# A hybrid kernel on one core: attention a reordered so that products are used half a step later, and the causal mask of attention b's maxima moved from TensorE to VectorE

## The chip, the cores and the metric

The kernel runs on one core of a Trainium2 chip. The metric is the device time of one execution in microseconds (us). One execution was profiled; its instructions are recorded engine by engine: PE is TensorE (PEld its weight loads), DVE is VectorE, ACT is ScalarE, POOL is GpSimd, SP is SyncE, which here only starts transfers.

## The reference

The input x is 8 batches of 512 tokens of 128 features, in float32. Four layers follow, each added to x after a layer norm:

```python
x = x + attn_a(layernorm(x))   # its own norm; kt_v = k^T v per head; softmax(kt_v); q @ that; @ w_out
x = x + ffn(layernorm(x))      # 8 experts, the 2 best per token, gelu, then a norm of its own
x = x + attn_b(layernorm(x))   # 16 heads of size 8, causal softmax(q k^T), @ v, @ Wo
x = x + ffn(layernorm(x))
```

In attention b every head has a 512 x 512 matrix of logits whose upper triangle is masked by a large negative number.

## The kernel before

The five engines run programs of their own, each in the order in which its code is written, and meet through semaphores. The program has these stages: **attention a** (a loop over `A_STEPS`, 12 steps for 8 batches), a table of expert tiles and **the experts** of the first layer (39 tiles of 256 tokens), **attention b** (a loop over `B_STEPS`, one step a head, 128 heads), the experts of the second layer, and a last combination.

Attention a is pipelined over batches. In step i the engines work on batch i (norm `la`, products k, v and q: `kv_q`, lines L1203 and L1208), on batch i-1 (`ktv` L1214, its softmax `ktv_max`, `softmax_exp` and `ktv_soft`, `lin` L1222, `lin_out` L1229 and L1230, `x1_sum` L842), on batch i-2 (norm `l1` into `H`, `turn` of H, `router`, `router_1`) and on batch i-3 (`router_2`, `rank`, `slots`). What counts is how these stand to one another on each engine. On DVE a step of before runs from `ktv_max(i-1)` by the norms, `router_2` and `ktv_soft(i-1)` to `kv_bias(i)`, `x1_sum(i-1)`, `router_1(i-2)` and, at the top of the next step, the `l1` statistics. On PE it is `ktv(i-1)`, `lin(i-1)`, `turn`, `rank`, `lin_out(i-1)`, `turn` of H, `kv_q(i)`, `router(i-2)`.

POOL computes the inverse square roots of the norms (`rstd`, L351), fills constants in between (`setup_...`; `pad_rows` L438, `k_alone` L450, `V` L451), and sends each batch's rows to their experts by 8 indirect transfers (`scatter(i-4)`, L361). The experts wait for all 64 of them.

SP asks for the rows of x (`load_x`), two batches ahead into a ring of two buffers, and for `fill`, which writes 1056 KB pad rows into DRAM, twice per batch.

In attention b a step is one head. PE computes the head's logits with the queries on the partitions in three units (`logits`, L1323; 512 columns, 384 + 128 columns, 256 columns) into two PSUM banks in turn, and adds the mask to the diagonal blocks of a unit by one more product, identity times `later` in bf16 (L1327). DVE takes the maximum of each row by four `TENSOR_REDUCE` a head (`maxima`, L1051). Six heads later PE computes the logits again, transposed (`pairs`, L1338, with a mask of its own in L1342); ACT takes the exponential. Every fourth head PE multiplies four heads' exponentials by V (`values`, L1353, 32 matmuls). PE may write a bank again only when DVE has taken the maxima that lie in it (`max_done`).

## Time and profile before

| | us |
|---|---|
| three runs, median | 1100.69 (1099.6 to 1100.83) |
| the profiled execution, its own time | 1096.38 |
| its span, first to last instruction | 1094.6 |
| attention a until the experts start | about 190 |
| attention b | about 489 (377 to 866) |

The profiled execution took 1.8 us more than its span, and 4.3 us less than the median. Busy times in the page are sums over a whole engine; the mean granted clock of TensorE was 0.888 of full speed over the span.

### The profile page before, as it was taken

The page shows a single profiled execution, that of the slowest core. Times are in us where ns is not written, and L with a number is a line of the kernel's source. Part 1 is how long each engine was busy: PE and PEld are TensorE (multiplying, and loading weights), DVE is VectorE, ACT ScalarE, POOL GpSimd, SP SyncE. Part 2 cuts the span into 40 slices and gives each one's busy share as a digit, 9 for nine tenths or more (in the row PEclk, how much of TensorE's full clock was granted, in tenths as well). Part 3 has the DMA queues.
Part 4 walks back from the last instruction along what each step waited for, and adds up shares of the span by engine and source line. Part 5 has one row for each costly group of instructions (what it writes and reads, how often), then busy time and mean ns, then how long its engine had stood idle before and what let it go on. Part 6 is the DMA issues. An engine that isn't in the chain of part 4 may idle for free.

```text
span 1094.6 us, 18673 instructions
## 1 busy us (share of the span) xinstructions
PE 840.1 (77%) x5870; PEld 648.6 (59%) x5870; DVE 612.5 (56%) x2294; ACT 422.9 (39%) x908; POOL 410.3 (37%) x415
## 2 busy tenths in 40 slices
PE   3566750999994499998989898989998359999800
PEld 2444530899994256665656565665665249999800
DVE  2666552232222387778796978787865413322276
ACT  2222310444441135545545454545555124444312
POOL 3636656475553110104031131304020428555545
PEclk9758765999997579999999999999999769999955
DMA  3937503676673342415234161515250057767452
GB/s 102 294 99 234 191 30 118 185 236 233 224 230 113 131 131 87 148 68 158 97 103 153 39 196 39 177 59 165 68 181 1 27 166 229 239 227 226 153 158 77
DMA packets 113825, 158.53 MB, mean 145 GB/s; under 512 B 12672, under 2 KB 84352, under 8 KB 113728
## 3 DMA queue, kind: packets, MB, share of 16 engines
q1 hardware_dynamic: 93408, 92.27, 26.8%
q10 hardware_dynamic: 11232, 46.17, 13.6%
q0 software_dynamic: 9088, 18.89, 4.9%
q8 instruction: 49, 0.80, 0.3%
q14 instruction: 48, 0.39, 0.1%
HBM read 84.83 MB, written 72.45 MB: 144 GB/s over the span
## 4 chain that ended last, share of the span: by engine, by line
PE 58%; DVE 26%; issue 4%; DMA 4%; POOL 4%; ACT 1%; SPq 1%; ACTq 0%; DVEq 0%; POOLq 0%
PE bank L1287 13%; PE bank L1278 13%; DVE hmax L1051 8%; PE bank L1353 7%; PE bank L1323 6%; PE bank L1338 4%; POOL xg L361 3%; PE bank L1195 3%; PE bank L1327 2%; DVE arena L1015 2%; PE bank L1269 2%; DVE z L999 2%; DVE l_st L789 2%; PE bank L1342 1%; PE bank L1306 1%
## 5 line engine op out<-in xcount | busy, mean ns | idle before, releaser
L651 ACT ACTIVATE arena<-bank 128x512 f32<-128x512 f32 (+1 forms) x392 | 200.2, 528 | 199.9 <-PE bank L1342 153.4
L1051 DVE TENSOR_REDUCE hmax<-bank 128x1 f32<-128x512 f32 (+3 forms) x512 | 221.2, 483 | 87.8 <-PE bank L1327 82.0
L1323 PE MATMUL bank<-k_alone,q_stack 128*128 128x512 f32 (+3 forms) x512 | 176.8, 388 | 40.0 <-DVE hmax L1051 27.2
L651 ACT ACTIVATE yl<-bank,arena 128x256 f32<-128x256 f32 x312 | 122.9, 475 | 159.6 <-PE bank L1278 159.5
L1338 PE MATMUL bank<-q_stack,k_alone 128*128 128x512 f32 (+3 forms) x512 | 169.1, 371 | 2.3 <-ACT arena L651 2.3
L361 POOL DMA_INDIRECT xg<-H,slot x128 | 124.8, 975 | 91.5 <-DVE slot L895 55.4
L1287 PEld LDWEIGHTS bank<-arena,yl 128*128 128x128 f32 x1248 | 151.3, 192 | 3.9
L1287 PE MATMUL bank<-arena,yl 128*128 128x128 f32 x1248 | 151.6, 275 | 0.0
L1278 PE MATMUL bank<-arena 128*128 128x256 f32 x624 | 150.6, 385 | 0.0
L370 POOL DMA_INDIRECT yg<-z,dest x104 | 99.9, 960 | 108.2 <-DVE dest L969 88.1
L1323 PEld LDWEIGHTS bank<-k_alone,q_stack 128*128 128x128 f32 x512 | 92.2, 201 | 60.8 <-DVE hmax L1051 44.0
L1278 PEld LDWEIGHTS bank<-arena 128*128 128x128 f32 x624 | 114.7, 194 | 12.8
L1327 PE MATMUL bank<-ident_b,later 128*128 128x128 bf16 (+1 forms) x384 | 97.6, 254 | 0.0
L975 DVE TENSOR_TENSOR z<-bank,arena 128x256 f32<-128x256 f32 x52 | 22.1, 425 | 132.0 <-PE bank L1287 132.0
L1342 PE MATMUL bank<-later,ident_b 128*128 128x128 bf16 (+1 forms) x384 | 95.5, 249 | 0.0
L351 POOL TENSOR_TENSOR l_rs<-l_ve,minus_half 128x4 f32<-128x4 f32 x24 | 25.1, 1045 | 181.9 <-DVE l_ve L795 181.7
L1338 PEld LDWEIGHTS bank<-q_stack,k_alone 128*128 128x128 f32 x512 | 90.9, 198 | 3.8 <-issue 3.0
L351 POOL TENSOR_TENSOR z_rs<-z_ve,minus_half 128x4 f32<-128x4 f32 x16 | 17.0, 1060 | 195.0 <-DVE z_ve L795 195.0
L1353 PE MATMUL bank<-arena,V 128*32 128x512 f32 (+3 forms) x1024 | 75.5, 435 | 0.6 <-ACT arena L651 0.6
L1269 PE MATMUL bank<-ident,arena 128*128 128x128 f32 x156 | 31.0, 282 | 46.8 <-DMA arena<-xg 46.8
L370 POOL DMA_INDIRECT yg<-arena,dest x52 | 49.9, 960 | 39.2 <-DVE dest L969 27.9
L1327 PEld LDWEIGHTS bank<-ident_b,later 128*128 128x128 bf16 x384 | 37.9, 99 | 31.9 <-issue 16.3
(184 smaller groups left out, 1067.5 us busy)
## 6 DMA issues: line engine op xcount, KB each, us to landing
arena<-in_experts ACTq DMA_DIRECT2D x78, 578.0 KB
xg<-pad_rows SPq DMA_DIRECT2D x34, 1056.0 KB, 8.2
arena<-xg SPq DMA_DIRECT2D x78, 132.0 KB
q_stack<-q_rows SPq DMA_DIRECT2D x32, 256.0 KB, 2.6
k_alone<-k_rows SPq DMA_DIRECT2D x128, 64.0 KB, 2.3
yl<-yg SPq DMA_DIRECT2D x24, 256.0 KB, 4.9
k_rows<-parts SPq DMA_DIRECT2D x24, 256.0 KB, 2.6
q_rows<-parts SPq DMA_DIRECT2D x24, 256.0 KB, 2.2
```

The costliest lines, as they stand in the source:

```text
L361: nc.gpsimd.indirect_dma_start(xgs[n // B][:, :], bass.IndirectOffsetOnAxis(slot[:, n % 2, t, c:c + 1], 0), H[:, b, t, :], None,).then_inc ...
L370: nc.gpsimd.indirect_dma_start(yg[:, :], bass.IndirectOffsetOnAxis(dest[k][:, c:c + 1], 0), y_[k][:, c, :], None,).then_inc(S[f"y_scattere ...
L651: return nc.scalar.activation(out_, in_, fn, **kw).then_inc(S[name], 1)
L1051: nc.vector.tensor_reduce(hmax[:, p, j, qt:qt + 1], src[:, c:c + (qt + 1) * P], AX.X, ALU.max).then_inc(S["max_done"], 1)
L1269: ins = nc.tensor.transpose(bank[4 + n % 2][:, c * P:(c + 1) * P], xs[k][:, c, 0:P], ident[:, :])
L1278: nc.tensor.matmul(bank[f][:, 0:TS], w_cur[k][:, f * P:(f + 1) * P], xT[n % 2], start=True, stop=True).then_inc(S["up"], 1)
L1287: ins = nc.tensor.matmul(bank[6 + n % 2][:, c * P:(c + 1) * P], g_[n % 2][:, f, c * P:(c + 1) * P], w_cur[k][:, F + f * P:F + (f + 1) * P] ...
L1323: nc.tensor.matmul(to[:, c0:c0 + (qt + 1) * P], q_stack[:, n % RK, qt * P:(qt + 1) * P], k_alone[:, n % RK, h % 4, 0:(qt + 1) * P], start= ...
L1327: nc.tensor.matmul(to[:, c0:c0 + len(qts) * P], later[:, :], ident_b[:, None, :].to_broadcast([P, len(qts), P]), start=False, stop=True, s ...
L1338: nc.tensor.matmul(to[:, c0:c0 + L - kt * P], k_alone[:, n % RK, h % 4, kt * P:(kt + 1) * P], q_stack[:, n % RK, kt * P:L], start=kt == kt ...
L1342: nc.tensor.matmul(tri, ident_b[:, :], later[:, None, :].to_broadcast([P, len(kts), P]), start=False, stop=True, skip_group_check=True).th ...
L1353: ins = nc.tensor.matmul(PV[j * HS:(j + 1) * HS, kt * P:L], V[:, b % 2, kt, 4 * g + j, :], probs(4 * n + j, a, a + L - kt * P), start=kt = ...
```

## The change

Two things are changed. **In attention a** the code of a step is put in another order on four engines: `x1_sum` and the `l1` statistics of batch i-2 and `kv_bias` of batch i-1 now open DVE's step i, `router_1` runs a step later, and on PE `lin` and `lin_out` stand behind `kv_q`. POOL clears `k_alone` first of all, then the pad rows behind the first `rstd`; it fills attention b's constants in step 1 instead of 2, and a batch's 8 scatters are no longer split around `rstd("la")`. SP asks for x of batches 2 and 3 ahead of all fills, and from then on four batches ahead. **In attention b** the mask product behind `logits` (L1327) is gone: 128 heads with 3 of them. Instead DVE's `TENSOR_REDUCE` becomes a `tensor_tensor_reduce`, which adds a mask tile from SBUF to the logits, writes the sum as bf16 to a scratch tile of two buffers and gives the row's maximum as its accumulator.

```diff
+            setup_keys()
             rstd("la", 0)
+            setup_planes()
...
+            for n in range(2, 4):
+                load_x(n)
             sp.wait_ge(S["pool_const"], made["planes"])
             for n in range(B):
                 fill(0, n)
-                if n + 2 < B:
-                    load_x(n + 2)
+                if n + 4 < B:
+                    load_x(n + 4)
...
                     for qt, c in Q_UNIT[u].items():
-                        nc.vector.tensor_reduce(hmax[:, p, j, qt:qt + 1], src[:, c:c + (qt + 1) * P], AX.X, ALU.max
-                                                ).then_inc(S["max_done"], 1)
+                        m = (qt + 1) * P
+                        if at("max_done", h, done[0]) > 1:
+                            ve.wait_ge(S["max_done"], at("max_done", h, done[0]) - 1)
+                        nc.vector.tensor_tensor_reduce(
+                            out=masked[:, done[0] % 2, 0:m], in0=src[:, c:c + m], in1=mask[:, L - m:L], scale=1.0,
+                            scalar=NEG, op0=ALU.add, op1=ALU.max, accum_out=hmax[:, p, j, qt:qt + 1]
+                        ).then_inc(S["max_done"], 1)
...
             for i in A_STEPS:
                 if 0 <= i - 2 < B:
+                    x1_sum(i - 2)
+                    ve.wait_ge(S["x1_done"], at("x1_done", i - 2, 1))
                     stats("l1", X[:, i - 2, :, :], i - 2, 1e-5)
+                if 0 <= i - 1 < B:
+                    kv_bias(i - 1)
+                if 0 <= i - 3 < B:
...
+                    router_1(i - 3, bank[7])
+                if i < B:
+                    residual_terms(i)
+                    wait(ve, "xn_turned", i - 2, 1)
+                    norm("la", nrm[i % 2], x0[i % 2], i)
...
-                c0 = Q_UNIT[u][qts[0]] + qts[0] * P
-                nc.tensor.matmul(to[:, c0:c0 + len(qts) * P], later[:, :],
-                                 ident_b[:, None, :].to_broadcast([P, len(qts), P]), start=False, stop=True,
-                                 skip_group_check=True).then_inc(S["logit_mm"], 1)
```

**PE in a step of attention a.** The rows of a step before, from `ktv` (L1214) to `router` (L1237):

```order
L1214 MATMUL bank<-arena 128x128 x4
L1222 MATMUL bank<-arena 128x512
L1195 MATMUL bank<-ident,arena 128x128 x4
L1247 MATMUL bank<-picks,before 128x32
...
L1254 MATMUL bank<-so_far,ones_b 128x32
L1229 MATMUL bank<-wout,arena 128x128 x4
L1230 MATMUL bank<-bout,ones_f 128x512
L1195 MATMUL bank<-ident,H 128x128 x4
L1203 MATMUL bank<-wqkv,arena 128x256 x4
L1208 MATMUL bank<-arena,wqkv 128x512
L1237 MATMUL bank<-wr,hT 128x8 x4
```

And now (L1228 is `ktv`, L1217 and L1222 `kv_q`, L1236 `lin`, L1251 `router`, L1243 and L1244 `lin_out`):

```order
L1228 MATMUL bank<-arena 128x128 x4
L1209 MATMUL bank<-ident,arena 128x128 x4
L1209 MATMUL bank<-ident,H 128x128 x4
L1217 MATMUL bank<-wqkv,arena 128x256 x4
L1222 MATMUL bank<-arena,wqkv 128x512
L1261 MATMUL bank<-picks,before 128x32
...
L1268 MATMUL bank<-so_far,ones_b 128x32
L1236 MATMUL bank<-arena 128x512
L1251 MATMUL bank<-wr,hT 128x8 x4
L1243 MATMUL bank<-wout,arena 128x128 x4
L1244 MATMUL bank<-bout,ones_f 128x512
```

`lin` and `lin_out` moved from the front of the step to its end, behind both transposes and `kv_q`; `ktv` keeps its place.

**POOL at the program's start.** Before, the two first `rstd` (L351) stood side by side, ahead of every large fill:

```order
L415 MEMSET ones_f 128x128
L351 TENSOR_TENSOR la_rs<-la_ve,minus_half 128x8 x2
L340 IOTA expert_id 128x64
L340 IOTA region 128x8
L421 MEMSET H 128x32x4
```

And now:

```order
L417 MEMSET ones_f 128x128
L447 MEMSET k_alone 128x8192
L353 TENSOR_TENSOR la_rs<-la_ve,minus_half 128x8
L440 MEMSET pad_rows 128x3168
L342 IOTA pad_rows 128x24
L442 MEMSET oT 128x512
L443 MEMSET oT 128x512
L353 TENSOR_TENSOR la_rs<-la_ve,minus_half 128x8
```

The key ring's fill stands ahead of the first `rstd`, and three fills stand between the first and the second.

**DVE in attention b.** Four maxima and what follows them at the end of a group of heads, before:

```order
L1051 TENSOR_REDUCE hmax<-bank 128x1 x4
L1059 CAST spread<-hmax 128x16
```

And now, where each maximum is two instructions, the pass and a read of the accumulator:

```order
L1063 ISA masked,hmax<-bank,mask 128x512
L1063 ISA hmax 128x1
L1063 ISA masked,hmax<-bank,mask 128x384
L1063 ISA hmax 128x1
L1063 ISA masked,hmax<-bank,mask 128x128
L1063 ISA hmax 128x1
L1063 ISA masked,hmax<-bank,mask 128x256
L1063 ISA hmax 128x1
L1074 CAST spread<-hmax 128x16
```

Four instructions a head became eight.

## Rows read from the trace of the kernel before

**Rows 1.** Two stages: busy time by engine, granted clock, DMA.

```profile
core 0: us, PE busy (x) PEld busy (x) DVE busy (x) ACT busy (x) POOL busy (x), PEclk, DMA share, GB/s
0.00:190.00 190.00, 98.64 (x409) 67.72 (x409) 97.01 (x525) 39.64 (x89) 105.67 (x117) 0.73 0.49 153
...
377.00:866.00 489.00, 438.71 (x3409) 299.49 (x3409) 367.93 (x1225) 240.81 (x467) 94.95 (x92) 0.97 0.34 109
```

**Rows 2.** Timeline of POOL, end of attention a: start us, duration us.

```profile
140.69 1.04 POOL L351 TENSOR_TENSOR l_rs<-l_ve,minus_half 128x4 f32<-128x4 f32 x1 [5.66 <-DVE l_ve L795]
...
156.23 1.04 POOL L351 TENSOR_TENSOR l_rs<-l_ve,minus_half 128x4 f32<-128x4 f32 x1 [4.43 <-DVE l_ve L795]
...
186.74 0.96 POOL L361 DMA_INDIRECT xg<-H,slot  x1 [0.30 <-issue]
```

**Rows 3.** Timeline of one step of attention a, DVE and PE.

```profile
103.48 0.69 DVE L842 TENSOR_TENSOR X<-bank,arena 128x512 f32<-128x512 f32 x1
...
105.74 0.86 DVE L789 BATCH_NORM_STATS2 l_st<-X 128x6 f32<-128x128 f32 x4
...
107.80 1.11 DVE L805 TENSOR_SCALAR arena<-arena,la_mv,la_rs 128x128 f32<-128x128 f32 x4
...
110.31 2.08 PE L1222 MATMUL bank<-arena 128*128 128x512 f32 x2 [4.64 <-DVE arena L819]
...
115.18 1.12 PE L1230 MATMUL bank<-bout,ones_f 1*128 1x512 f32 x2
...
116.72 1.89 PE L1203 MATMUL bank<-wqkv,arena 128*128 128x256 f32 x8
...
118.45 1.02 PE L1208 MATMUL bank<-arena,wqkv 128*128 128x512 f32 x2
...
120.07 0.69 DVE L842 TENSOR_TENSOR X<-bank,arena 128x512 f32<-128x512 f32 x1
```

**Rows 4.** Two single microseconds of that step; granted clock behind POOL's figures.

```profile
108.00:109.00 1.00, 0.00 (x0) 0.00 (x0) 1.00 (x6) 0.27 (x2) 0.89 (x2) 0.63 1.08 328
...
115.00:116.00 1.00, 1.00 (x4) 0.29 (x2) 0.00 (x0) 0.23 (x1) 0.81 (x2) 0.95 1.07 334
```

**Rows 5.** Timeline of the first steps: a wait for x, and fills on POOL.

```profile
11.54 0.17 DVE L825 TENSOR_SCALAR grow<-la_rs 128x4 f32<-128x4 f32 x1 [1.85 <-POOL la_rs L351]
...
18.07 2.74 POOL L438 MEMSET pad_rows<- 128x3168 f32 x1
...
31.41 0.87 DVE L789 BATCH_NORM_STATS2 la_st<-arena 128x6 f32<-128x128 f32 x4 [7.88 <-DMA arena<-in_x]
...
51.67 3.51 POOL L451 MEMSET V<- 128x4096 f32 x1
...
52.20 3.00 DVE L795 TENSOR_SCALAR l_ve<-l_mv 128x4 f32<-128x4 f32 x1
```

**Rows 6.** Groups by form in attention b: busy us, mean ns, idle before.

```profile
L1051 DVE TENSOR_REDUCE hmax<-bank 128x1 f32<-128x512 f32 x128 | 87.8, 686 | 82.3 <-PE bank L1327 81.7
...
L1323 PE MATMUL bank<-k_alone,q_stack 128*128 128x256 f32 x128 | 49.3, 386 | 31.8 <-DVE hmax L1051 27.2 <-ACT arena L651 3.8
```

**Rows 7.** Timeline of DVE: two neighbours in attention b, one in attention a.

```profile
518.46 0.69 DVE L1067 TENSOR_TENSOR q_stack<-q_stack,bank 128x512 fp32r<-128x512 f32 x1 [1.56 <-PE bank L1195]
519.06 1.68 DVE L1051 TENSOR_REDUCE hmax<-bank 128x1 f32<-128x512 f32 x4
...
49.29 0.08 DVE L857 MATCH_VALUE_LOAD topi<-top,lg 128x8 f32 x1
```

**Rows 8.** Timeline of PE in attention b: first product of three heads, and one pair.

```profile
497.23 0.50 PE L1323 MATMUL bank<-k_alone,q_stack 128*128 128x512 f32 x1
...
512.05 0.50 PE L1323 MATMUL bank<-k_alone,q_stack 128*128 128x512 f32 x1
...
518.18 0.48 PE L1323 MATMUL bank<-k_alone,q_stack 128*128 128x512 f32 x1
...
518.54 0.48 PE L1338 MATMUL bank<-q_stack,k_alone 128*128 128x512 f32 x1
```

More of the change, by code:

```diff
@@ L358, in scatter @@
                 gp.wait_ge(S[f"filled{b % 2}"], at(f"filled{b % 2}", n // 2, 32))
-                for t in ts:
+                for t in range(T):
                     for c in range(2):
@@ L1102, in _ @@
                     ktv_max(i - 1)
[L1103 to L1106 removed]
+                if 0 <= i - 2 < B:
+                    if i == 2:
+                        ve.wait_ge(S["pool_const"], made["router"])
+                    norm("l1", H[:, i - 2, :, 0:D], X[:, i - 2, :, :], i - 2)
                 if 0 <= i - 3 < B:
[L1108 to L1109 removed]
                     router_2(i - 3)
@@ L1382, in _ @@
                     turn(nrm[i % 2], 0, "xn_turned", i, ("xn_ready", i, 1))
-                if 0 <= i - 3 < B:
-                    if i == 3:
-                        pe.wait_ge(S["pool_const"], made["router"])
-                    rank(i - 3, 4)
-                if 0 <= i - 1 < B:
-                    lin_out(i - 1)
                 if 0 <= i - 2 < B:
@@ L1393, in _ @@
                     kv_q(i)
+                if 0 <= i - 3 < B:
+                    rank(i - 3, 4)
+                if 0 <= i - 1 < B:
+                    lin(i - 1)
                 if 0 <= i - 2 < B:
-                    router(i - 2, 4)
+                    router(i - 2, 7)
+                if 0 <= i - 1 < B:
+                    lin_out(i - 1)
             counts(0)
```

63 lines of the change are left out of this document (26 added, 37 removed).

## Prediction, on record before the changed kernel ran

> **What bounds the kernel now.** I read the table of stages first [rows 1]. In attention a no engine is busy for more than 106 of 190 us, and TensorE's clock is at 0.73: engines wait for one another. In attention b PE is busy 439 of 489 us and DVE 368, so PE leads and DVE is close. The other stages are not touched.
>
> Then the timeline of one step of attention a [rows 3]. `x1_sum` starts at 103.48 and the next at 120.07: a step is 16.6 us. From 103.48 to 110.3 DVE works and PE stands idle at the end of it for 4.6 us, since `lin` (L1222) waits for `ktv_soft`; from 110.31 until behind 118.45 PE works and DVE mostly waits. The two take turns. The idle time has a second price: the granted clock falls to half (1.2 GHz) within it and is back at 2.4 GHz only near 115.0, some 4.7 us into PE's stretch [rows 4]. `lin` takes 2.08 us at half speed; L1230, of the same columns, takes 1.12 at full speed [rows 3].
>
> The stage does not end with DVE or PE, though, but with POOL's transfers [rows 2]: the `rstd` of batch 6 starts at 140.69, that of batch 7 at 156.23, and from there 24 scatters run back to back until 187.7. So the stage ends 31.5 us behind `rstd("l1", 7)`, and what the new order is worth is read at that instruction.
>
> In attention b [rows 6] PE waits 31.8 us ahead of the 256-column unit, mostly for DVE's maxima, and DVE waits 82.3 us ahead of the 512-column maxima, for PE: those are the heads with `values`, where PE has other work and only two banks of logits are ahead. A group of four heads, such as 497.23 to 512.05 [rows 8], is 14.8 us.
>
> **Attention a, the step.** I follow the new order from `x1_sum(i-2)` round to the next. On DVE: `x1_sum` and `router_1` 2.26 (103.48 to 105.74), `l1` statistics, `ktv_max` and the residual terms 2.06 (to 107.80), `kv_bias` 1.25 (two of `x1_sum`'s form, 0.6 to 0.7 each), the two norms 1.1 each: 7.7 us [rows 3]. Then PE, at full clock: the transposes of H 0.5 (an estimate: four passes where L1203 has eight of double width in 1.89), `kv_q` 1.73 + 1.02, `rank` 0.15, `lin` 1.05, `router` 1.0 while ACT copies `lin`'s result, `lin_out` 1.0 + 1.05: 7.55 us. Together 15.25. `lin` now stands behind `kv_q` in the queue, and with it `lin_copy`, `lin_out` and the next step's `x1_sum`; so the engines still take turns, only `router_2`, `ktv_soft`, the `la` statistics and `slots` (about 4 us of DVE) have moved beside PE's work. PE stands idle for about 3.5 us at the top of the step (until `kv_bias`), then works in pieces. If the clock falls there, as in [rows 4], the first 4.7 us of the stretch from H's transposes run at half speed and cost 2.35 more: 17.6. I take half of the steps for each: 16.4, against 16.6 before. From the products of batch 3 to those of batch 7 that is four steps, -1; before, the first of them was longer, as the start shows below, and I count 1 us more: -2.
>
> **Attention a, the start.** Before, `la` statistics of batch 2 waited 7.88 us for x, which was asked for behind a fill [rows 5]; now it is asked for ahead. Before, the fill of V (3.51 us) held up a TENSOR_SCALAR of four columns, which took 3.00 us instead of 0.17, until the fill was over; the key ring's fill, ahead of V's, can do the same, and I put that at half as much, 1.5. The key ring's is now at a time when DVE has hardly begun (about 0.5), V's a step earlier, where I expect it to meet less. Against that, the pad fill of 2.74 us now starts right behind the first `rstd`, at the moment when DVE issues the residual terms (11.54 before) and the first norm, both TENSOR_SCALAR: 2.7 us, and up to 1 us more for the two fills behind it. ACT's first instruction, a table load, now waits for the transposes as well: 1.3. These costs fall on the first products; step 1 had slack of about that size behind `lin_out(0)`. What stays, step by step, is about 5.5 us earlier at the products of batch 3. The sum of the rows' gains alone would be 12.4, that of the costs 5.5: net 5 to 7.
>
> The stall of a TENSOR_SCALAR behind a memset is row, not theory; the Trainium skill, "SBUF — State Buffer", on the shared port pair, says that a GpSimd op and a DVE op in a 2-port mode exclude each other for the whole instruction, whoever starts first. The trace agrees (3.00 us beside 3.51), and by that rule it speaks against this change's order of `rstd` and pad fill; a rule of shared bandwidth would have made those 2.7 us less.
>
> **Attention a, the end.** Against `kv_q(7)`, `x1_sum(6)` now stands a PE part later: 8 us instead of 3.1. But its statistics follow at once and not behind `router_1`: 1.6 us back. +3.2. From batch 6 to batch 7 `rstd` was 15.5 us [rows 2]; the new loop without `kv_q`, PE at half clock, gives 16.5: +1. POOL's scatters (10.1 us a batch) fit in either. The split of the scatters around `rstd("la")` costs nothing: that `rstd` is wanted a step later. Sum for the stage: -2 - 5.5 + 3.2 + 1 = -3.3, say -3.5.
>
> **Attention b.** PE loses three masks a head. A 512-column unit with its mask takes 0.36 us from start to start [rows 8], 0.213 of it for 512 columns at 2.4 GHz; so a mask costs at most 0.15 there and at least its own columns, 0.05 to 0.11. I take 0.32 for a head (0.21 to 0.45).
>
> DVE: a TENSOR_REDUCE stays one pass. The new pass is not in the trace; the nearest row, a TENSOR_TENSOR of 512 columns from PSUM and SBUF, occupies 0.60 us to the next start, just as the reduction of 512 does [rows 7]. So the pass costs nothing more (below: 0, above: rival 3). The read of the accumulator has no row; MATCH_VALUE_LOAD, also an instruction that moves no stream, takes 0.08 and 0.07 to its successor [rows 7]. I take 0.07, bounds 0.03 (hidden under the pass) and 0.19 (a small cast). Four a head: 0.28, for 512 maxima 36 us of DVE. The wait for the last maximum but one is long over.
>
> By the Trainium skill, "Vector Engine (DVE) Microarchitecture Reference", § 5.2, an instruction costs about 75 ns beside its columns; by it the read would be 0.075, an estimate that would add 2 us to the sum below.
>
> What of this is on the path? In a group of four heads the last place where PE waits for DVE is the third unit of the head with `values`. Where DVE leads, 13 of a group's maxima lie ahead of it: +0.9; back come the first unit's mask (0.15) and that of the third (0.12): +0.6. Two of a batch's four groups are such (497.23 to 512.05 is one). In the group from 512.05 PE led until its last head; it loses three heads' masks until DVE leads: -0.9. The fourth, whose first head PE leads, comes out at 0. Sum +0.3 a batch, +2 for the six in the middle; the first 0, the last, where DVE has little else, -3. The 12 masks of each of 32 groups (41 us) and the 36 us of reads nearly cancel, because 27 us of PE's waits grow. Attention b: -1.
>
> **Sum.** The profiled execution's own 1096.4 us, which lies 4.3 below the median of the runs shown: -3.5 - 1 = -4.5, so 1091.9 in its terms and 1096 by the median.
>
> **Rivals.** *1: the clock stays high.* PE's pauses in the new step are shorter (3.5 and twice under 1.5 us instead of 4.6), so the clock may not fall: 15.25 a step, attention a -10, total 1089 (1084 to 1091). For it: shorter pauses. Against: the clock fell some 2.5 us into a pause [rows 4]. *2: slower, by the accumulator read.* At 0.12 us instead of 0.07 every DVE-led group has 13 x 0.05 more: 0.65, and about 2.4 a batch, +17 in attention b: 1112. It decides from 0.09 on. For it: a second instruction per maximum on the engine that already holds PE up for 27 us. Against: short instructions on DVE follow at 0.07. *3: the pass runs at half rate.* 1.33 us a head more on DVE, 170 us, of which its 82 us of waiting cover half: about 1190. The skill's same page, § 7, says that this instruction's family halves with two non-bf16 SBUF sources; here one source is PSUM, and the row of 0.60 speaks against it. *4: the step grows.* If PE never reaches full clock before `lin`, a step takes 18: attention a +3, total 1102. *5: PE led more than I think*, or the read is hidden: attention b -12, total 1085.
>
> **How the numbers follow.** Forecast as worked out 0.40 (of it 0.10 within 0.2%); rival 1 0.17; rival 5 0.10; rival 2 0.15; rival 4 0.15 (0.05 within); rival 3 0.03. Faster by over 0.2% (2.2 us, about what a measurement of this kernel can tell from no change) 0.57, within 0.15, slower 0.28. The range, 1082 to 1112, leaves out rival 3, half of rival 2's upper side and the ends of 1 and 5.
>
> **What the new profile would show.** A step of attention a of 16.4 us; 15.3 with the clock at 1.00, or 17.6. No wait for x in DVE's first steps; DVE's first norm 2.7 us longer beside the pad fill. `rstd` of batch 7 at about 153 instead of 156. In attention b a pass of 0.69 us for 512 columns and a read of 0.07; PE's waits for maxima grown from 27 to 50 us or more, DVE's idle time shrunk, the length 488. A pass over 0.8 us or a read over 0.1 makes me wrong on the slow side, a clock that does not fall on the fast side.

## The result, and the profile of the changed kernel

| | us |
|---|---|
| before, 4 runs on the same chip | 1100.67 |
| changed, 4 runs | 1083.42 (1080.4 to 1085.04) |
| ratio | 0.9848, 95% interval 0.9832 to 0.9864 |
| predicted | 1096, range 1082 to 1112 |

The changed kernel is 17 us faster; 4.7 were forecast. The profiled execution took 1083.12 us, its span 1081.4, against 1094.6: the span is 13.2 shorter. The difference of the medians is 4 us larger because the profiled execution of before was itself 4.3 us under its median.

Where the 13.2 us lie is read from instructions that both traces have. The 64th scatter starts 3.6 us earlier (183.12 instead of 186.74), and so does the first expert product. From the first product of attention b to the first transposed one (`pairs`) of its last head it was 472.0 us and is 461.6: 10.4 us less. Between the two stages and behind them the traces differ by under 1 us. In this pair of executions attention a thus gave what was forecast for it (-3.5), and attention b gave 10 where 1 was forecast. The median asks for 4 us more, and the experiments on the order show that attention a gives more than 3.5 on the median.

Stages of the changed kernel, in the columns of [rows 1]:

```profile
0.00:186.40 186.40, 100.86 (x409) 72.68 (x409) 96.27 (x525) 38.76 (x89) 105.95 (x119) 0.72 0.51 156
374.00:853.00 479.00, 408.99 (x3027) 275.92 (x3027) 370.76 (x1737) 244.73 (x467) 94.78 (x92) 0.97 0.35 111
```

In attention b PE lost 30 us of busy time, and DVE gained 3 for 512 more instructions. That last figure is the first sign that the accumulator's read, on whose price the forecast for this stage hung, costs very little.

**Attention b on DVE.** Timeline of one head (start, duration):

```profile
508.19 0.69 DVE L1063 CUSTOM_DVE_ANT_0 masked<-bank,mask 128x512 bf16<-128x512 f32 x1
508.81 0.08 DVE L1063 DVE_READ_ACCUMULATOR2_ANT hmax<- 128x1 f32 x1
508.81 0.55 DVE L1063 CUSTOM_DVE_ANT_0 masked<-bank,mask 128x384 bf16<-128x384 f32 x1
509.28 0.08 DVE L1063 DVE_READ_ACCUMULATOR2_ANT hmax<- 128x1 f32 x1
509.28 0.29 DVE L1063 CUSTOM_DVE_ANT_0 masked<-bank,mask 128x128 bf16<-128x128 f32 x1
509.50 0.09 DVE L1063 DVE_READ_ACCUMULATOR2_ANT hmax<- 128x1 f32 x1
509.51 0.42 DVE L1063 CUSTOM_DVE_ANT_0 masked<-bank,mask 128x256 bf16<-128x256 f32 x1
```

The read has a duration of 0.08, but the next pass starts in the same hundredth as the read: it lies beside the pass that follows. What counts is from start to start. The median distances over 128 heads are 0.610, 0.478 and 0.227 us behind the passes of 512, 384 and 128 columns, where `TENSOR_REDUCE` had 0.601, 0.465 and 0.198; and 0.468 instead of 0.449 from the pass of 256 to the cast that follows a group. So the new form costs 0.009 to 0.029 us more per maximum, 0.07 a head; 0.28 was forecast.

Groups by form in attention b of the changed kernel, which answer to [rows 6]:

```profile
L1063 DVE CUSTOM_DVE_ANT_0 masked<-bank,mask 128x512 bf16<-128x512 f32 x128 | 87.9, 687 | 74.1 <-PE bank L1336 73.8
L1063 DVE DVE_READ_ACCUMULATOR2_ANT hmax<- 128x1 f32 x512 | 42.5, 83 | 0.0
L1336 PE MATMUL bank<-k_alone,q_stack 128*128 128x256 f32 x128 | 50.7, 396 | 47.5 <-DVE hmax L1063 41.9 <-ACT arena L658 4.0
```

The pass itself took 687 ns, as the reduction did (686). PE's idle time ahead of the 256-column unit grew from 31.8 to 47.5 us: a part of what PE saved turned into waiting for DVE, as forecast, but with less of DVE's time to wait for.

**Attention a.** Timeline of one step, to be laid beside [rows 3]:

```profile
99.86 0.69 DVE L850 TENSOR_TENSOR X<-bank,arena 128x512 f32<-128x512 f32 x1 [2.94 <-PE bank L1244]
103.33 2.08 PE L1228 MATMUL bank<-arena 128*128 128x128 f32 x8 [3.51 <-DVE arena L842]
106.10 1.12 PE L1209 MATMUL bank<-ident,arena 128*128 128x128 f32 x4 [0.70 <-DVE arena L813]
107.64 1.11 PE L1209 MATMUL bank<-ident,H 128*128 128x128 f32 x4 [0.43 <-DVE H L813]
108.55 3.59 PE L1217 MATMUL bank<-wqkv,arena 128*128 128x256 f32 x8
111.97 1.04 PE L1222 MATMUL bank<-arena,wqkv 128*128 128x512 f32 x2
115.85 1.12 PE L1244 MATMUL bank<-bout,ones_f 1*128 1x512 f32 x2
117.01 0.69 DVE L850 TENSOR_TENSOR X<-bank,arena 128x512 f32<-128x512 f32 x1 [2.94 <-PE bank L1244]
```

and three single microseconds of it, the granted clock behind POOL's figures as in [rows 4]:

```profile
101.00:102.00 1.00, 0.00 (x0) 0.00 (x0) 0.93 (x9) 0.00 (x0) 0.00 (x0) 0.88 1.09 323
111.00:112.00 1.00, 1.00 (x4) 0.72 (x4) 0.00 (x0) 0.00 (x0) 0.96 (x1) 0.50 1.09 338
112.00:113.00 1.00, 1.00 (x9) 0.43 (x7) 0.00 (x0) 0.00 (x0) 0.73 (x1) 1.00 1.12 334
```

The step is 17.15 us (those around it 17.1 to 17.4), longer than the 16.6 of before. PE pauses for 3.5 us behind `lin_out`, the clock falls to half (1.2 GHz) within the pause, and PE then works in pieces, with 0.7 and 0.4 us between them; full clock is back at 112.0. Before, the pause lay ahead of `lin`, and the half clock fell on `lin`, `rank` and the first transposes, and the large product `kv_q` ran at full speed (1.89 us for its first part [rows 3]). Now `kv_q` stands behind the pause and takes 3.59.

**The start.** DVE and POOL in the first steps, answering to [rows 2, 5]:

```profile
12.24 2.68 DVE L833 TENSOR_SCALAR grow<-la_rs 128x4 f32<-128x4 f32 x1 [1.85 <-POOL la_rs L353]
...
26.78 0.86 DVE L797 BATCH_NORM_STATS2 la_st<-arena 128x6 f32<-128x128 f32 x4
...
152.64 1.04 POOL L353 TENSOR_TENSOR l_rs<-l_ve,minus_half 128x4 f32<-128x4 f32 x1 [5.09 <-DVE l_ve L803]
...
183.12 0.96 POOL L363 DMA_INDIRECT xg<-H,slot  x1 [0.30 <-issue]
```

The statistics of batch 2 no longer wait 7.88 us for x. `grow` is held up beside the pad fill for 2.68 us, as forecast. `rstd` of batch 7 stands at 152.64, "about 153".

### The profile page after: what moved, and what is told of

Its sections match the earlier page's. It is cut to its first block, busy times and chain, and to the rows that moved or that the text cites. A ratio compares the mean times of both kernels' runs of the same rounds, so it can differ in the third digit from the quotient of the medians.

```text
span 1081.4 us, 18781 instructions
## 1 busy us (share of the span) xinstructions
PE 812.7 (75%) x5486; PEld 629.8 (58%) x5486; DVE 614.8 (57%) x2806; ACT 426.1 (39%) x908; POOL 410.7 (38%) x417
## 4 chain that ended last, share of the span: by engine, by line
PE 57%; DVE 26%; issue 7%; DMA 4%; POOL 3%; ACT 1%; SPq 1%; DVEq 0%; ACTq 0%; POOLq 0%
PE bank L1301 13%; PE bank L1292 13%; DVE masked L1063 8%; PE bank L1363 7%; PE bank L1336 5%; PE bank L1348 4%; PE bank L1209 3%; PE bank L1217 2%; POOL xg L363 2%; DVE arena L1023 2%; PE bank L1283 2%; DVE l_st L797 2%; DVE z L1007 2%; PE bank L1320 2%; DVE H L813 1%
## 5 line engine op out<-in xcount | busy, mean ns | idle before, releaser
L658 ACT ACTIVATE arena<-bank 128x512 f32<-128x512 f32 (+1 forms) x392 | 204.1, 528 | 183.1 <-PE bank L1352 147.0
L1063 DVE CUSTOM_DVE_ANT_0 masked<-bank,mask 128x512 bf16<-128x512 f32 (+3 forms) x512 | 223.3, 488 | 74.1 <-PE bank L1336 73.8
L1348 PE MATMUL bank<-q_stack,k_alone 128*128 128x512 f32 (+3 forms) x512 | 149.4, 333 | 2.3 <-ACT arena L658 2.3
L1348 PEld LDWEIGHTS bank<-q_stack,k_alone 128*128 128x128 f32 x512 | 87.3, 191 | 10.8 <-issue 3.0
L1352 PEld LDWEIGHTS bank<-later,ident_b 128*128 128x128 bf16 x384 | 37.2, 97 | 44.6 <-issue 33.5
L1363 PEld LDWEIGHTS bank<-arena,V 128*32 128x32 f32 x1024 | 30.2, 109 | 44.4 <-issue 37.3
```

The source lines that it names most:

```text
L658: return nc.scalar.activation(out_, in_, fn, **kw).then_inc(S[name], 1)
L1063: nc.vector.tensor_tensor_reduce(out=masked[:, done[0] % 2, 0:m], in0=src[:, c:c + m], in1=mask[:, L - m:L], scale=1.0, scalar=NEG, op0=AL ...
L1348: nc.tensor.matmul(to[:, c0:c0 + L - kt * P], k_alone[:, n % RK, h % 4, kt * P:(kt + 1) * P], q_stack[:, n % RK, kt * P:L], start=kt == kt ...
L1352: nc.tensor.matmul(tri, ident_b[:, :], later[:, None, :].to_broadcast([P, len(kts), P]), start=False, stop=True, skip_group_check=True).th ...
L1363: ins = nc.tensor.matmul(PV[j * HS:(j + 1) * HS, kt * P:L], V[:, b % 2, kt, 4 * g + j, :], probs(4 * n + j, a, a + L - kt * P), start=kt = ...
```

## Experiments

Every kernel was timed in five rounds against the kernel before; a ratio is to that kernel. "Length of attention b" is from the first product of the first head to the first transposed product of the last, as above, in the one profiled execution; the nine traces that have the changed kernel's attention b lie between 461.5 and 463.2, so such a length is known to 1.7 us.

### The two parts apart

The kernel before with the mask part alone, and the changed kernel with attention b as before:

```diff
--- before
+++ e1_mask
-                c0 = Q_UNIT[u][qts[0]] + qts[0] * P
-                nc.tensor.matmul(to[:, c0:c0 + len(qts) * P], later[:, :],
-                                 ident_b[:, None, :].to_broadcast([P, len(qts), P]), start=False, stop=True,
-                                 skip_group_check=True).then_inc(S["logit_mm"], 1)
...
-                        nc.vector.tensor_reduce(hmax[:, p, j, qt:qt + 1], src[:, c:c + (qt + 1) * P], AX.X, ALU.max
-                                                ).then_inc(S["max_done"], 1)
+                        nc.vector.tensor_tensor_reduce(
+                            out=masked[:, done[0] % 2, 0:m], in0=src[:, c:c + m], in1=mask[:, L - m:L], scale=1.0,
+                            scalar=NEG, op0=ALU.add, op1=ALU.max, accum_out=hmax[:, p, j, qt:qt + 1]
+                        ).then_inc(S["max_done"], 1)
```

In e2_order the same lines are turned back in the changed kernel.

> The kernel before with the second part of the change alone: no mask product behind the query-major logits, the mask added by VectorE in the maximum. Attention a is as before. Theory A (the two parts add, and the mask part is worth more than forecast because the accumulator's read costs almost nothing): 10 to 13 us less than before, attention b 10 us shorter, the four maxima of a head spaced by 0.61, 0.48, 0.21 and 0.36 us. Theory B (the mask part is worth the 1 us that was forecast and the order of attention a made the rest, or the two depend on each other): within 3 us of before.

> The changed kernel with attention b as before (mask product on TensorE, TENSOR_REDUCE on VectorE); the start and the order of attention a are the new ones. Theory A: 3 to 5 us less than before, of it about 7 at the products of batch 3, -2 in the steps (17.15 us against 16.6) and the rest given back at the stage's end. Theory B: 13 us or more less than before.

| | median us | ratio | length of attention b |
|---|---|---|---|
| before | 1100.71 | | 472.0 |
| e1_mask | 1092.83 | 0.9925 [0.9906, 0.9945] | 463.2 |
| e2_order | 1095.25 | 0.9938 [0.9915, 0.996] | 472.1 |

The mask part alone gives 8.3 us (6 to 10) and the order alone 6.8 (4.4 to 9.4): together 15, against 17 for both (16.7 by the ratio, 17.3 by the medians). They add, within their intervals, and theory B is out. Neither size was met, though: 10 to 13 were expected of the mask part, 3 to 5 of the order. In the trace of e1_mask attention b is 8.8 us shorter, where 10 were expected; two executions of that code can differ by as much.

The forecast had 3.5 for the order and the start, which the interval around 6.8 does not reach. In the profiled pair it was less: the last scatter of e2_order starts at 184.58, 2.2 us earlier than before. The profiled execution of before was a fast one, and the three traces with the old loop show one way in which others can be slower: from `x1_sum` of batch 5 to that of batch 6 it was 16.8 us in before, but 19.7 both in e1_mask and in e9_start, with TensorE at half clock from `lin` through `kv_q`. Whether that is what the unprofiled executions of before have is not shown.

### VectorE's form and TensorE's product apart

```diff
--- changed
+++ e4_both
+                c0 = Q_UNIT[u][qts[0]] + qts[0] * P
+                nc.tensor.matmul(to[:, c0:c0 + len(qts) * P], later[:, :],
+                                 ident_b[:, None, :].to_broadcast([P, len(qts), P]), start=False, stop=True,
+                                 skip_group_check=True).then_inc(S["logit_mm"], 1)
```

The start and stop flags of the products go back with it.

> The changed kernel with the mask product on TensorE kept as well, so that the mask is added twice: the price of VectorE's new form alone, read against e2_order, and the price of the product alone, read against the changed kernel. Theory A: VectorE's form costs 0.01 to 0.02 us a maximum, 13 of them in a group that VectorE leads: 2 to 4 us over e2_order, so 9 to 13 over the changed kernel. Rival: VectorE has slack enough to hide it, equal to e2_order within 1 us. Rival: the new form is the dear half and the product the cheap one: 8 us or more over e2_order.

Measured: 1100.8 us, ratio 0.9986 [0.9971, 1.0001], attention b 475.9 long. Over e2_order that is 5.3 us by the ratios and 3.8 by the length of attention b: the whole price of VectorE's new form for 512 maxima. Over the changed kernel attention b is 14.3 us longer (15 by the ratios), the price of the product. Its groups, in the columns of [rows 6]:

```profile
L1063 DVE CUSTOM_DVE_ANT_0 masked<-bank,mask 128x512 bf16<-128x512 f32 x128 | 87.8, 686 | 79.2 <-PE bank L1341 79.1
L1337 PE MATMUL bank<-k_alone,q_stack 128*128 128x256 f32 x128 | 49.3, 385 | 34.2 <-DVE hmax L1063 29.2 <-ACT arena L658 4.0
```

The two halves are now seen singly: +4 on DVE, -14 on PE. Theory A holds for VectorE's form (2 to 4 expected), while the product is dearer than its 9 to 13. By the lengths both rivals are out, the one that DVE's form is free only narrowly; by the ratios alone, with their intervals, 5.3 could be 8. The product also held DVE up within a head: from the pass of 512 columns to the next the mean, not the median, is 0.681 us here and 0.679 before, and 0.612 in the changed kernel.

### A dearer read

The read's price cannot be changed, but it can be made up to what the forecast took, by one short instruction more:

```diff
--- changed
+++ e5_tick
+        tick = sb("tick", [P, B * NH, 4])
...
                         ).then_inc(S["max_done"], 1)
+                        nc.vector.tensor_copy(tick[:, h, done[0]:done[0] + 1], ones_f[:, 0:1])
                         done[0] += 1
```

> The changed kernel with one more short instruction of VectorE behind every maximum of attention b (a copy of one column, 512 of them; I take 0.07 us to its successor). This gives the accumulator's read the price that the forecast gave it and somewhat more. Theory A (what failed was that price and nothing else): 13 x 0.07 = 0.9 us for each group of heads that VectorE leads, two or three of four: 14 to 22 us over the changed kernel. Rival C (TensorE leads attention b everywhere, and VectorE's instructions are free): under 5 us. Rival D (the forecast's formula is too small, every maximum counts): 36 us, 0.07 for each of 512.

Measured: 1101.89 us, ratio 1.001 [0.9997, 1.0024], 17.8 us over the changed kernel by the ratios; attention b 481.9 long, 20.3 more than in the changed kernel, in a profiled execution that was the slowest of twelve (1105.91). Median start to start of the passes is now 0.675, 0.538 and 0.272 us, so a maximum costs 0.074 more than `TENSOR_REDUCE` did, almost exactly the 0.07 of the forecast. Only ahead of the cast that closes a group, 32 of 512 times, is the tick hidden (0.457 us to the cast).

```profile
L1068 DVE COPY tick<-ones_f 128x1 f32<-128x1 f32 x512 | 76.0, 148 | 0.0
L1338 PE MATMUL bank<-k_alone,q_stack 128*128 128x512 f32 x128 | 64.3, 502 | 17.7 <-DVE hmax L1064 9.5 <-DMA k_alone<-k_rows 7.9
L1338 PE MATMUL bank<-k_alone,q_stack 128*128 128x256 f32 x128 | 51.1, 399 | 50.6 <-DVE hmax L1064 41.8 <-ACT arena L659 7.3
```

PE now waits for maxima ahead of the 512-column unit too, 9.5 us where it had been 0.2. At the forecast's own price the mask part would have lost 8 to 10 us in attention b (7.9 by the ratios of e5_tick and e2_order, 9.9 by the lengths), not gained 1, and the whole change would have gained nothing. Between the two points, 0.0175 us a maximum and -10.4 us, 0.074 and +9.9, the break-even of attention b lies near 0.05; that of the whole kernel, by the ratios, near 0.07. The slope is 20.3 us (17.8) for 512 x 0.057 = 29 us of DVE's time: some 60 to 70% of it ends on the path. Not all of that is waiting: over the same products PE's busy time rose from 400.2 to 407.0 us and the mean granted clock fell from 0.98 to 0.96.

The size is within theory A's 14 to 22, and C and D are out. But its premise, that the price was all that failed, does not hold: then this kernel's attention b would have come out 1 us under before, 9 over the changed kernel, and not 20.

### The pad fill at the start

```diff
--- changed
+++ e6_pad
             rstd("la", 0)
-            setup_planes()
...
                 if i == 0:
                     setup_routers()
+                    setup_planes()
```

> The changed kernel with the pad rows' fill back where it was, behind the router constants of step 0. By the trace the fill holds up one instruction of VectorE for 2.68 us instead of 0.17 (grow) and so every product of step 0. Theory F (that block is on the path): first transposes at 13.5 instead of 16.1, and 1 to 2.5 us off the whole. Rival (the slack of the first steps, or the clock's phase, takes it up, or the later fills of DRAM, which then start later, hold up the scatters): within 1 us of the changed kernel, or slower.

Measured: 1083.42 us, ratio 0.9853 [0.9838, 0.9868], the same as the changed kernel: theory F is out, its rival holds. The trace:

```profile
12.23 0.17 DVE L833 TENSOR_SCALAR grow<-la_rs 128x4 f32<-128x4 f32 x1 [1.85 <-POOL la_rs L353]
...
30.91 0.69 DVE L850 TENSOR_TENSOR X<-bank,arena 128x512 f32<-128x512 f32 x1 [5.38 <-PE bank L1244]
...
47.95 0.69 DVE L850 TENSOR_TENSOR X<-bank,arena 128x512 f32<-128x512 f32 x1 [7.95 <-PE bank L1244]
```

`grow` takes 0.17 us once no fill lies beside it, and the first `x1_sum` comes 2.8 us earlier (30.91 instead of 33.71). The second is where it was (47.95 and 48.02): the products of batch 2 now ran at half clock, 5.06 us instead of 2.75 for `kv_q`. The stall is real, and its 2.7 us are gone by the products of batch 3 (56.56 and 56.64). By the Trainium skill, "SBUF — State Buffer", on the shared port pair, a GpSimd instruction and a VectorE instruction in a 2-port mode exclude each other for the whole instruction, whoever comes first; the trace agrees (0.17 alone, 2.68 beside the fill).

### The new start with the old loop

```diff
--- before
+++ e9_start
+            setup_keys()
             rstd("la", 0)
+            setup_planes()
...
+            for n in range(2, 4):
+                load_x(n)
```

with `setup_attention` in step 1 and `load_x(n + 4)` behind each fill, as in the change.

> The kernel before with the new start alone: the key ring cleared first, the pad rows' fill behind the first rstd, attention b's constants a step earlier, rows of x asked for ahead of the fills and four batches ahead. The order of the loop's steps and the mask product are as before. If the start is worth what the forecast said, the wait of 7.9 us for x is gone and the whole is 4 to 7 us shorter than before; if the new order of the steps is what removed most of it, under 2 us.

Measured: 1095.04 us, ratio 0.9952 [0.9933, 0.9971], so 5.3 us less than before, against 6.8 for start and order together (e2_order). That is within the 4 to 7 expected of the start. The new order of the loop by itself is worth 1.5 us, less than the two intervals can tell from nothing. In the profiled execution, the slowest of six, the start's gain was lost again in one step: `rstd` of batches 5 and 6 stand 19.8 us apart instead of 16.8, and there PE worked from 123.93 to 136.2 at half clock without a pause. Here are `lin`, which begins that stretch, and the clock at its end:

```profile
123.93 2.08 PE L1227 MATMUL bank<-arena 128*128 128x512 f32 x2 [4.66 <-DVE arena L824]
...
135.00:136.00 1.00, 1.00 (x3) 0.39 (x2) 0.61 (x2) 0.00 (x0) 0.00 (x0) 0.50 0.06 21
136.00:137.00 1.00, 1.00 (x7) 0.63 (x6) 0.90 (x6) 0.25 (x1) 0.00 (x0) 0.88 0.00 0
```

The trace of e1_mask has the same in the same step (from 127.67 to 140.1), that of before has it not there but in an earlier one (58.13 to 70.7). The old loop does that in some steps and not in others; why is open.

### The clock

From step 3 on PE is given work whose result nobody reads, into a bank that is free then:

```diff
--- changed
+++ e7_clock
+            def busy(k):
+                for _ in range(k):
+                    nc.tensor.matmul(bank[5][:, :], ones_f[:, :], ones_f[:, None, :].to_broadcast([P, T, P]),
+                                     start=True, stop=True)
...
             for i in A_STEPS:
+                if 3 <= i < B:
+                    busy(3)
                 if 0 <= i - 1 < B:
                     ktv(i - 1)
+                if 3 <= i < B:
+                    busy(1)
```

> The changed kernel with idle work for TensorE in attention a from step 3 on: three products of 512 columns ahead of ktv and one behind it, written to a bank that nothing reads then, with 1.07 us each at full clock. Theory G (the step is 17.15 us because the clock falls in the pause behind lin_out): the granted clock stays at 1.00 from step 4 on, kv_q takes 1.7 us instead of 3.6, the step 15.0 to 15.5 us, and the whole is 7 to 10 us shorter. Rival (the step is bound by VectorE and the queues' order): the clock stays high but the step shrinks by less than 0.5. Rival (the idle work itself delays ktv): step 17 or more.

Measured: 1074.92 us, ratio 0.9781 [0.9762, 0.9801], 7 us under the changed kernel by the ratios; theory G holds and both rivals are out. Timeline of a step and its clock:

```profile
92.80 2.84 PE L1385 MATMUL bank<-ones_f 128*128 128x512 f32 x6
92.90 0.69 DVE L850 TENSOR_TENSOR X<-bank,arena 128x512 f32<-128x512 f32 x1 [2.94 <-PE bank L1244]
...
96.37 1.16 PE L1228 MATMUL bank<-arena 128*128 128x128 f32 x8 [0.73 <-DVE arena L842]
...
101.11 1.89 PE L1217 MATMUL bank<-wqkv,arena 128*128 128x256 f32 x8
...
107.86 0.69 DVE L850 TENSOR_TENSOR X<-bank,arena 128x512 f32<-128x512 f32 x1 [2.89 <-PE bank L1244]
```

```profile
100.00:110.00 10.00, 9.38 (x44) 6.06 (x45) 6.11 (x37) 3.93 (x9) 6.46 (x6) 1.00 1.09 335
```

The idle products do not delay `ktv`: it starts 3.47 us behind `x1_sum` in both kernels. The step is 14.96 us, `ktv` 1.16 instead of 2.08, `kv_q` 1.89 instead of 3.59, the last scatter at 171.79 instead of 183.12. The clock costs this loop 2.2 us a step.

### Another order on VectorE

```diff
--- changed
+++ e8_norms_first
-                    router_1(i - 3, bank[7])
+                    router_lg(i - 3, bank[7])
                 if i < B:
                     residual_terms(i)
                     wait(ve, "xn_turned", i - 2, 1)
                     norm("la", nrm[i % 2], x0[i % 2], i)
+                if 0 <= i - 2 < B:
...
+                    norm("l1", H[:, i - 2, :, 0:D], X[:, i - 2, :, :], i - 2)
                 if 0 <= i - 1 < B:
...
                     ktv_max(i - 1)
-                if 0 <= i - 2 < B:
...
-                    norm("l1", H[:, i - 2, :, 0:D], X[:, i - 2, :, :], i - 2)
                 if 0 <= i - 3 < B:
-                    router_2(i - 3)
+                    router_pick(i - 3)
                 if 0 <= i - 1 < B:
                     ktv_soft(i - 1)
+                if 0 <= i - 3 < B:
+                    router_2(i - 3)
```

`router_lg` is the first instruction of `router_1`, `router_pick` its other eleven.

ScalarE takes `xn_ready`, `softmax_exp`, `ratios` in this order.

> The changed kernel with another order of VectorE's step in attention a: of router_1 only the read of the bank stays ahead of the norms, its other eleven instructions (1.4 us) go behind ktv_max; the l1 norm stands ahead of ktv_max; ScalarE turns xn_ready to the front. If what leads from one x1_sum to the next is VectorE until the second norm and then TensorE at half clock, both transposes and kv_q come 0.9 us earlier: step 16.2, the whole 4 to 6 us shorter. Rival (what is moved comes back at rank, which waits for router_2): step unchanged within 0.2, within 1 us.

Measured: 1068.68 us, ratio 0.9728 [0.9708, 0.9747]: 13 us under the changed kernel, two to three times what was expected. The steps took 14.1 to 14.4 us, one 15.1, not 16.2. One of them:

```profile
106.12 0.69 DVE L851 TENSOR_TENSOR X<-bank,arena 128x512 f32<-128x512 f32 x1 [2.94 <-PE bank L1254]
109.58 2.08 PE L1238 MATMUL bank<-arena 128*128 128x128 f32 x8 [3.50 <-DVE arena L843]
111.45 1.06 PE L1219 MATMUL bank<-ident,arena 128*128 128x128 f32 x4
112.31 1.06 PE L1219 MATMUL bank<-ident,H 128*128 128x128 f32 x4
113.38 2.26 PE L1227 MATMUL bank<-wqkv,arena 128*128 128x256 f32 x8
```

```profile
113.00:114.00 1.00, 0.98 (x4) 0.54 (x3) 0.93 (x9) 1.00 (x5) 0.69 (x2) 0.53 1.11 339
114.00:115.00 1.00, 1.00 (x6) 0.90 (x5) 0.92 (x7) 1.00 (x4) 0.69 (x2) 1.00 1.08 338
```

From 109.58 on PE has work without a pause, and full clock is back at 114.0, as `kv_q` begins: 4.4 us. In the changed kernel, with two pauses between `ktv` (from 103.33) and `kv_q`, it was back at 112.0, behind the whole first part of `kv_q`: 8.7 us behind `ktv`'s start, but again 4.4 behind the end of the last pause (107.64). The figure is not fixed: the other steps of this trace have 2.9 to 5.8. Of the 2.8 us that this step is shorter, 1.4 lie ahead of `kv_q` (7.26 us behind `x1_sum` instead of 8.69), on VectorE's way, and 1.3 behind its start, in the clock.

The half of it that closes the pause behind `ktv` but leaves the one ahead of H's transposes; on ScalarE `softmax_exp` goes back ahead of `xn_ready`:

```diff
--- e8_norms_first
+++ e11_pick_late
-                if i < B:
-                    xn_ready(i)
                 if 0 <= i - 1 < B:
                     softmax_exp(i - 1)
+                if i < B:
+                    xn_ready(i)
...
-                if 0 <= i - 2 < B:
...
-                    norm("l1", H[:, i - 2, :, 0:D], X[:, i - 2, :, :], i - 2)
                 if 0 <= i - 1 < B:
...
                     ktv_max(i - 1)
+                if 0 <= i - 2 < B:
...
+                    norm("l1", H[:, i - 2, :, 0:D], X[:, i - 2, :, :], i - 2)
```

> Only one half of e8_norms_first: router_1's eleven later instructions behind both norms (and router_2 behind ktv_soft, ScalarE's ratios behind xn_ready); ktv_max stays ahead of the l1 norm, and softmax_exp ahead of xn_ready. By the trace of the changed kernel both norms come 0.5 us earlier, TensorE's pause behind ktv is nearly closed but the one ahead of H's transposes stays. If the clock comes back sooner only when TensorE works without a gap: step 16.0 to 16.7, 4 to 7 us under the changed kernel. If the sum of moved instructions is what counts (1.4 of e8's 1.9 us): step 15, 9 or 10 us under the changed kernel.

Measured: 1088.07 us, ratio 0.9884 [0.9866, 0.9902]. Both expectations fell. The step is 17.1 us, as without the move, and the whole no faster, by the ratio 4.8 us slower than the changed kernel beside it. Its six executions fall in two groups, 1082.7 and 1083.0, which is the profiled one, and four of 1087.8 to 1088.5 with a granted clock of 0.878 instead of 0.883 to 0.885; the trace shows the first kind.

```profile
102.81 2.08 PE L1238 MATMUL bank<-arena 128*128 128x128 f32 x8 [3.51 <-DVE arena L843]
104.67 1.06 PE L1219 MATMUL bank<-ident,arena 128*128 128x128 f32 x4
106.61 1.12 PE L1219 MATMUL bank<-ident,H 128*128 128x128 f32 x4 [0.87 <-DVE H L814]
107.51 3.62 PE L1227 MATMUL bank<-wqkv,arena 128*128 128x256 f32 x8
```

`kv_q` starts 8.17 us behind `x1_sum` instead of 8.69, and takes 3.62 us at half clock all the same; then the second part, which had 1.04, takes 1.47. What was won on VectorE's way was given back in the clock. Full clock is back at 111.8, 5.2 us behind the end of the last pause (106.61). Moving 1.4 us of work gave nothing; with the second half, the exchange of `ktv_max` and the norm on VectorE and of `softmax_exp` and `xn_ready` on ScalarE, the last pause was closed and the 13 us came. Which of the two exchanges did it no run tells.

### The changed kernel once more

No edit; this run shows how far two executions of one program differ.

> The changed kernel once more, on the chip and with the runs of before that e10_clock_norms and e11_pick_late have. 16 to 19 us less than before. Its profile shows how far two executions of one program differ in attention a: I expect the step of 17.15 us again, and the first rstd of batch 1 up to 3 us later or earlier with the phase of the clock.

Measured: 1080.81 us, ratio 0.984 [0.9822, 0.9858]. The steps of its profile are 16.0 to 17.0 us and not 17.15 throughout, the last `rstd` at 150.1 instead of 152.6: two executions of one program differ by 2.5 us in attention a, and `kv_q` of batch 3 took 3.4 us in the one and 4.8 in the other. Attention b was 461.5 long, the same within 0.1.

### Both together

The first is e8_norms_first with `busy(3)` ahead of `ktv` in steps 3 to 7. The second goes on from it:

```diff
--- e10_clock_norms
+++ e12_clock_last
-                if 3 <= i < B:
+                if 3 <= i <= B:
                     busy(3)
...
+                if i == B:
+                    busy(1)
                 if 0 <= i - 3 < B:
                     rank(i - 3, 4)
```

> VectorE's step as in e8_norms_first and the idle products of e7_clock ahead of ktv (three a step; the one behind ktv is left out, since TensorE no longer pauses there). If the clock and the order are two separate prices: granted clock 1.00, kv_q 1.9 us, step 13.2 to 13.6 us where e8_norms_first has 14.3, the whole 3 to 6 us under e8_norms_first. Rival (with a shorter step POOL's scatters, 10.1 us a batch and the rstd among them, or the fills of DRAM become what ends the stage): step shorter, but the last scatter not earlier by more than 1 us. Rival (order already gave what the clock can give): no difference.

> The kernel of e10_clock_norms with idle products in one step more, the one behind the last kv_q: three ahead of ktv(7) and one behind the transposes of H. In e10_clock_norms that step ran at half clock and took 16.1 us from x1_sum to x1_sum. If the clock is its price, ktv, lin, router and lin_out take 5.3 us less together, of it about 3 on the way to x1_sum(7): step 12.5 to 13.5 us, the whole 2 to 4 us under e10_clock_norms. Rival (POOL's scatters of the batches before are still running and the stage's end does not move): within 1 us of it.

| | median us | ratio | step | last scatter at |
|---|---|---|---|---|
| e8_norms_first | 1068.68 | 0.9728 [0.9708, 0.9747] | 14.1 to 15.1 | 167.6 |
| e10_clock_norms | 1066.87 | 0.9688 [0.9674, 0.9703] | 13.1 to 13.5 | 163.8 |
| e12_clock_last | 1062.26 | 0.9657 [0.9635, 0.968] | 13.1 to 13.3 | 159.5 |

Timeline of e12_clock_last, one step and the first row of the next:

```profile
101.24 0.69 DVE L851 TENSOR_TENSOR X<-bank,arena 128x512 f32<-128x512 f32 x1 [1.78 <-PE bank L1254]
...
104.71 1.16 PE L1238 MATMUL bank<-arena 128*128 128x128 f32 x8 [0.73 <-DVE arena L843]
107.60 1.91 PE L1227 MATMUL bank<-wqkv,arena 128*128 128x256 f32 x8
...
114.38 0.69 DVE L851 TENSOR_TENSOR X<-bank,arena 128x512 f32<-128x512 f32 x1 [2.94 <-PE bank L1254]
```

In e10_clock_norms the step behind the last `kv_q` had no idle products, ran at half clock and took 16.1 us; in e12_clock_last it takes 12.3. By the ratios e10_clock_norms is 4.4 us under e8_norms_first and e12_clock_last 3.4 under e10_clock_norms, both as expected. e12_clock_last is the fastest of the series: 3.4% under the kernel before and about 21 us under the changed one, all of that in attention a.

## Why the prediction was wrong in its size

**The step that failed** is the term for attention b, "I take 0.07", four a head, 36 us of DVE's time. The read and all that came with it measured 0.0175 us on the mean, 9 us of DVE's time; it lay below even the lower bound of 0.03. The 0.07 came from MATCH_VALUE_LOAD, which had been chosen for its likeness: an instruction that moves no stream. But that row stands behind another short instruction, and the read stands behind a pass of 128 to 512 columns. The tick of e5_tick, a copy of one column behind the read, does cost 0.057, so what the row says of short instructions holds; the read is not one of them.

By the Trainium skill, "Vector Engine (DVE) Microarchitecture Reference", § 5.2, a built-in instruction of one or two sources costs about 75 ns beside its columns. For the tick the trace comes near (57 ns); for the accumulator's read, to which the forecast had applied the figure as an estimate, it does not (17.5 ns with the changed pass), and the measurement decides.

**A second step of the same stage** was hidden by the first: what the mask product gives back. The forecast's own slope was right, 18 us from 0.07 to 0.12 in rival 2, which is 0.7 of the 26 us that 512 reads make of 0.05, and e5_tick measured 0.6 to 0.7. But e5_tick has the forecast's price, and attention b comes out at +9.9 us (+7.9 by the ratios) where the sum had -1. So at any price of the read the sum stood 9 to 11 us too low. By that slope a read that is free would have left -26 for the product; by e4_both it is worth 14. Two reasons can be read off: PE's busy time fell by 30 us (439 to 409) and not by the 41 that 0.32 a head would make, and half of those 30 turned into waits. Which group of heads the sum had wrong is not shown.

The two errors ran against each other. By the forecast's own slope, a read of 0.0175 would have led to -20 in attention b. Rival 5 named the hidden read with -12 and a total of 1085, and -10.4 and 1083.4 came; its mechanism was right, and its number was nearer than the sum's slope would have made it. Rival 2, that a dear read makes the kernel slower, is real as a mechanism, and its threshold was set too high: the whole kernel breaks even near 0.07, where the forecast had it decide from 0.09 on.

**PE's side** went the way that was written, with the size just named. Waits for maxima grew (27.2 to 41.9 us; 50 were expected), and the pass cost nothing beyond the reduction (rival 3 is out: 687 ns beside 686). The stage was to take 488 us; by the same count it takes 479.

**Attention a** came out at -3.6 in the profiled pair for -3.5, and that is luck twice over. First, not by its terms. The start gained 9.3 us at the products of batch 3 (65.92 to 56.64), not 5.5; e6_pad shows one reason: the 2.7 us of the pad fill were counted as a cost and are gone by then. The four steps cost +1.5, not -2. From `kv_q(7)` to the last `rstd` it was +4.2, as 3.2 + 1. Second, the pair is not typical: the other profile of the changed kernel, a2_after_again, has -9.0 at the start, -1.3 in the four steps and +4.1 at the end, together -6.1, and by the medians of e2_order start and order give 6.8 (4.4 to 9.4). So this term was too small as well, by about 3 of the 12.6 us that the forecast missed by; the start was undersized in both profiles.

The 16.4 of a step was no working but a mean of two cases, 15.25 at full clock and 17.6 at half (the PE terms in it add up to 7.5 rather than 7.55, which changes nothing). One execution had 17.1 to 17.4 in every step, the other 16.0 to 17.0; the clock fell in every step of both, and what differed is when it came back. The working for half clock was close, and that for full clock too: 14.96 in e7_clock, with the last scatter 15 us earlier than before where rival 1 had 10, most of the rest the start's. Rival 1, that the clock stays high by itself, is out, and rival 4 (18 us, +3) as well. "No wait for x" and "`rstd` of batch 7 at about 153" were right for the profiled execution.

Open: what decides when the clock returns. e8_norms_first against e11_pick_late fits that it returns sooner when no pause interrupts the work, but one of e9_start's steps has 12 us of work without a pause at half clock. Also open is why four of e11_pick_late's six executions were 5 us slower than its profiled one.

## What to carry to other kernels

Read an unknown instruction's price from start to start and from a row in the same place, here behind a long pass; where the price times its count decides the sign, work out the break-even from the engine's waits before choosing a value. In a loop in which TensorE pauses, look at which product stands behind the pause: a reordering that moves the largest product into the half-clock stretch loses there what it gains in dependencies. When two cases of the clock are worked out, carry both to the end as two forecasts instead of averaging them, and take a second profile of the same program before a stage's few microseconds are called explained: here two profiles differed by 2.5 us in attention a. When a forecast has a free parameter, compare its whole line with the runs and not one point of it: the slope was right and the level was not.

## What the runs showed of the hardware

- The accumulator's read of an add-and-max pass is recorded with 83 ns, and pass and read together take 9 to 29 ns more from start to start than a plain reduction; the pass has the pace of a plain reduction, with a float32 mask from SBUF and a bf16 result beside.
- A copy of one column costs 57 ns behind that read (median start to start 0.675 instead of 0.610 us, 0.538 instead of 0.478, 0.272 instead of 0.227), though its record reads 148.
- Three float32 products of 512 columns in a pause of 3.5 us, and one behind `ktv`, kept TensorE at full clock (1.00 instead of falling to 0.50) and did not delay `ktv` (3.47 us behind `x1_sum` with them and without): the loop's step fell from 17.15 to 14.96 us.
- With PE at work without a pause from `ktv` on (109.58) full clock was back at 114.0; with pauses of 0.7 and 0.4 us behind `ktv` (from 103.33) it was back at 112.0, and the large product in between ran at 1.2 GHz. In one step each of e9_start (123.93 to 136.2) and e1_mask (127.67 to 140.1) 12 us of work without a pause stayed at 1.2 GHz.
